# Two attention passes and an expert layer: the way from the first pass to the second is moved onto TensorE, and four orders of work are changed

## The chip, the cores and the metric

One NeuronCore of a Trainium2 chip runs the whole kernel. The metric is the device time of one execution in microseconds; of several executions the median is given.

## What is computed

The reference is a cross-attention of 64 sequences of 64 tokens with 128 features, and then a block of self-attention and a mixture of 8 experts. In the second part the two outer axes change places: what was the sequence becomes the batch.

```
x1  = x + Attn1(LN(x), ctx)             # 16 heads of 8; scores + decay by distance; softmax; wo, bo
src = LN(x1)                            # [64, 64, 128]; attention below runs over axis 0
a   = LN(src + Attn2(src)) * g1 + b1    # 16 heads of 8; softmax over axis 0
m   = sum over the 2 best of 8 experts of share * (relu(a @ w1[e].T + b1[e]) @ w2[e].T + b2[e])
out = x1 + LN(a + m) * g2 + b2
```

## The kernel before, in words

The 4096 tokens are 32 tiles (NT) of 128 rows. The first attention pass ("phase 0") takes tiles of two sequences each. The second ("phase 1") takes tiles of two columns of the transposed axes. Then 71 tiles (NM) of tokens, packed by expert, go through the experts, and a last stage combines, normalises and writes.

**A pass** is `run_attention(phase, step)`. Every engine walks the same steps k and in step k does its share for several tiles at once, each at its own distance from k; each engine's instructions run strictly in the order of the text. The distances that matter here are these. TensorE in step k does the scores of tile k (L1107, `scores`), the transposition of the attention output of tile k-3 (L1145), that of the input rows of tile k+3 (L1157), the K projection of tile k+2 (L1170), in the second pass the transposition of the normalised rows of tile k-7 (L1175) for the gate, the weighted sum of V of tile k-2 (L1195), the V and Q projections of tile k+2 (L1206, L1208), and the transpositions of the probabilities of tile k-1 (L1212) around the output projection of tile k-3 (L1232). `keep_warm` (L1072) is matmuls on ones, for the clock alone. ScalarE in step k copies the transposed probabilities of tile k-2 (L422), then waits for all of ps_y's transpositions of the step (L430 and below), then copies them out: attention output (L436), in the second pass the gate's tokens (L442), inputs (L448). Then come the exponentials of tile k-1 (L454), the first pass's normalised input rows (L462), the normalised output rows of tile k-6 (L469), and Q and V (L483, L490). VectorE adds the residual of tile k-4 to the projection (L839), takes its statistics, adds decay or takes maxima, and widens K (L886). GpSimd has the inverse square roots (L565, L567), the splitting of the expert weights in two (L583, L585), the residual's own bias (L594), and the subtraction of the maximum in the first pass (L619).

**Between the passes** the normalised rows of a tile (`res[:, p % 4, 1, :]`, from L469) go to `src_all` by two DMAs from SBUF to SBUF (`hand_over`, L257), which change the axes. All but two of these 64 are issued by SyncE in its step p+5; the second halves of the last two tiles are issued by ScalarE. The rows before normalisation go to `scratch` in HBM (L300), behind them in the same queue; VectorE at L839 overwrites a slot of `res` only when the store of four tiles earlier has landed. SyncE's same step then loads a piece of expert weights (L314) and of the experts' bias b1 (L315). The second pass begins with TensorE's transposition of `src_all` (L1157), which waits for all 64 hand-over DMAs; every tile of the second pass is transposed again there and copied by ScalarE (L448).

The experts' bias b1 gets the first layer norm's beta folded in: `shift_b1` (L1087, three matmuls of 512 columns for an expert, into ps_s or ps_pt) and `add_b1` (L809, one VectorE addition for an expert). The first of these additions has this wait, before the expert's own:

```
if e == 0:
    dve.wait_ge(const2_in, 16 * (NT + 1))    # all 32 pieces of b1, and b2
```

Experts 0 and 1 come at the end of VectorE's steps 34 and 35 of the first pass, the other six behind the pass. There are 6 steps of lead (k = -6 to -1) and 6 behind tile 31 in the first pass.

**The experts' stage.** While the second pass ends, GpSimd scatters tokens into `packed` by indirect DMA (`scatter`, L549, two for a tile of 128 tokens). Those of tiles 24 to 31 (16 scatters) come later: six at once behind the pass, ten between the results of the expert tiles 1 to 13, one behind each that is no multiple of four. In step k TensorE transposes tile k+1 (L1274), multiplies by w1 (L1283 to L1285), transposes (L1293), multiplies by w2 (L1308, L1309); VectorE adds the second bias (L989), takes the rows' places (L997) and stores (L1001), and GpSimd scatters the results of tile k-2 (L638). VectorE at L997 and L1001 waits for the results of four tiles earlier to have landed (`y_out`). Between the loads of tiles 40 to 47 SyncE reloads the residual, 8 DMAs of 256 KB from `scratch` to `x_all` (L373). These are read behind the experts (L1031).

**The last stage** works by 8 groups of four tiles: multiply by the shares (L526), add (L1055), statistics, normalise (L536), multiply by the gain and add the residual (`scale_and_add`, L1042 and L1044), and two DMAs of output from SyncE (L402).

## Time and profile before

| what | value |
|---|---|
| time of three executions | 593.7, 594.76, 596.16 us; median 594.76 |
| the profiled execution's own time | 596.07 us |
| its span | 594.2 us (1.9 us lie around it) |
| busy: TensorE matmul, VectorE, ScalarE, GpSimd | 504.6, 490.6, 388.4, 343.7 us |
| TensorE's granted clock, mean over the span | 0.935 of full speed |
| DMA moved | 42.67 MB, 72 GB/s in the mean |

Busy shares are means over stages with different limits. So the trace is read stage by stage. In a pass, the distance between two starts of the scores is the time of one step; in the experts' stage the distance between two starts of L1274 is the time of one tile. "Idle before" in square brackets says how long the engine stood still before an instruction, and what ended that. In the chain, each piece is only the part of an instruction in which it alone held up the end.

### The profile page before, as it was taken

To read this page: it belongs to the slowest core of one execution; us is meant where nothing else is said; L and a number is where in the kernel's file an instruction comes from. 1 tells how busy PE (TensorE), PEld (TensorE's weight loads), DVE (VectorE), ACT (ScalarE), POOL (GpSimd) and SP (SyncE) were. 2 spreads that over 40 slices of the span, in tenths; PEclk is the share of its full clock that TensorE was granted. 3 is DMA by queue.
4 is the path that set the end of the run, shared out by engine and by line. 5 is a ranking of instruction groups with operands and counts; after the bars stand their busy time and mean duration, and the time that the engine had idled before them with its cause. 6 is when DMAs were issued, how large, how long until landed. Compare 5 with 4: busy or idle time off the path is not lost.

```text
span 594.2 us, 18245 instructions
## 1 busy us (share of the span) xinstructions
PE 504.6 (85%) x6064; PEld 418.8 (70%) x6064; DVE 490.6 (83%) x1408; ACT 388.4 (65%) x881; POOL 343.7 (58%) x479
## 2 busy tenths in 40 slices
PE   8999899999987899999999976879999989996000
PEld 7687677777765687777787765768998879895000
DVE  3799789998864798889999986769998879898694
ACT  3789789989842688888888862324444434442893
POOL 3488869888861014238677878767544334444252
PEclk9999899999998999999999995889999999999555
DMA  5702423332221000001111112222232532221573
GB/s 160 195 20 79 116 58 89 84 92 84 77 78 35 2 1 17 15 20 48 45 41 34 52 41 67 60 69 78 83 85 57 143 106 62 59 61 36 178 177 71
DMA packets 58266, 42.67 MB, mean 72 GB/s; under 512 B 7504, under 2 KB 52688, under 8 KB 58176
## 3 DMA queue, kind: packets, MB, share of 16 engines
q1 hardware_dynamic: 53148, 32.31, 20.5%
q0 software_dynamic: 4320, 8.89, 4.7%
q8 instruction: 52, 0.85, 0.6%
q10 hardware_dynamic: 708, 0.30, 0.3%
q14 instruction: 38, 0.31, 0.2%
HBM read 23.22 MB, written 14.07 MB: 63 GB/s over the span
## 4 chain that ended last, share of the span: by engine, by line
PE 44%; POOL 19%; ACT 9%; issue 9%; DVE 9%; DMA 7%; SPq 1%; ACTq 1%; DVEq 0%; POOLq 0%
POOL prob L619 8%; PE ps_s L1107 6%; PE ps_pt L1212 6%; ACT prob L454 4%; DMA results<-probt,xs_place 4%; PE ps_pt L1293 4%; POOL w_split L585 3%; PE ps_s L1283 3%; PE ps_o L1309 2%; PE ps_y L1309 2%; PE ps_s L1285 2%; PE ps_s L1284 2%; PE ps_o L1195 2%; PE ps_o L1308 2%; PE ps_y L1308 2%
## 5 line engine op out<-in xcount | busy, mean ns | idle before, releaser
L638 POOL DMA_INDIRECT results<-probt,xs_place x71 | 68.9, 971 | 80.3 <-DVE probt L1001 70.8
L1212 PE MATMUL ps_pt<-shapes,prob 128*128 128x128 f32 x512 | 79.3, 279 | 9.0 <-ACT prob L454 6.8
L553 POOL DMA_INDIRECT packed<-x_all,slot_u x64 | 63.1, 986 | 34.6 <-issue 14.0
L512 ACT ACTIVATE h_hi<-ps_pt 128x512 fp32r<-128x512 f32 x71 | 42.5, 598 | 53.6 <-PE ps_pt L1293 53.6
L619 POOL TENSOR_TENSOR prob<-prob,neg_max 128x1024 f32<-128x1024 f32 x32 | 60.9, 1902 | 22.6 <-DVE neg_max L920 22.6
L454 ACT ACTIVATE prob<-prob 128x1024 f32<-128x1024 f32 x64 | 67.9, 1062 | 7.9 <-POOL prob L619 7.8
L1195 PE MATMUL ps_o<-vb,probt 128*64 128x18 f32 x2048 | 71.3, 212 | 2.1 <-ACT probt L422 1.0
L1107 PE MATMUL ps_s<-kx,q_sb 64*64 64x256 f32 x1024 | 70.6, 391 | 1.1 <-DVE prob L923 1.1
L422 ACT ACTIVATE probt<-ps_pt 128x1024 f32<-128x1024 f32 x64 | 65.5, 1024 | 8.9 <-PE ps_pt L1212 7.3
L1195 PEld LDWEIGHTS ps_o<-vb,probt 128*64 128x64 f32 x2048 | 65.0, 138 | 8.2 <-ACT probt L422 3.3
L1212 PEld LDWEIGHTS ps_pt<-shapes,prob 128*128 128x128 f32 x512 | 58.7, 142 | 15.7 <-ACT prob L454 15.3
L506 ACT ACTIVATE x_hi<-ps_in,columns 128x128 fp32r<-128x128 f32 x71 | 32.5, 457 | 44.7 <-PE ps_in L1274 44.7
L886 DVE SCALAR_TENSOR_TENSOR kx<-ps_qk,columns,shapes 128x512 f32<-128x512 f32 x64 | 47.5, 743 | 10.4 <-PE ps_qk L1170 6.3
L483 ACT ACTIVATE q_sb<-ps_in,bias_q,shapes 128x128 f32<-128x128 f32 x128 | 51.3, 455 | 7.2 <-PE ps_in L1208 7.1
L979 DVE SCALAR_TENSOR_TENSOR h_lo<-ps_pt,h_hi 128x512 fp32r<-128x512 f32 x71 | 48.8, 687 | 4.5 <-ACT h_hi L512 1.4
L877 DVE TENSOR_TENSOR prob<-ps_s,decay 128x1024 f32<-128x1024 f32 x32 | 39.2, 1225 | 15.5 <-PE ps_s L1107 15.3
L879 DVE TENSOR_REDUCE neg_max<-ps_s 128x16 f32<-128x1024 f32 x32 | 39.2, 1225 | 15.4 <-PE ps_s L1107 15.3
L974 DVE TENSOR_TENSOR probt<-ps_s,b_wide 128x512 f32<-128x512 f32 x71 | 48.4, 681 | 1.4 <-PE ps_s L1285 1.4
L1107 PEld LDWEIGHTS ps_s<-kx,q_sb 64*64 64x64 f32 x1024 | 33.6, 133 | 19.9 <-ACT q_sb L483 7.0
L1293 PE MATMUL ps_pt<-shapes,probt 128*128 128x128 f32 x284 | 43.3, 276 | 0.0
L1293 PEld LDWEIGHTS ps_pt<-shapes,probt 128*128 128x128 f32 x284 | 35.9, 142 | 9.6 <-issue 0.2
L923 DVE TENSOR_TENSOR prob<-ps_s,neg_max 128x1024 f32<-128x1024 f32 x32 | 38.5, 1202 | 0.0
(178 smaller groups left out, 1337.6 us busy)
## 6 DMA issues: line engine op xcount, KB each, us to landing
xs<-packed SPq DMA_DIRECT2D x71, 64.5 KB, 1.9
w_given<-in_expert_w SPq DMA_DIRECT2D x32, 128.0 KB, 2.5
ctx_in<-in_ctx SPq DMA_DIRECT2D x32, 64.0 KB, 3.1
b_wide<-in_b SPq DMA_DIRECT2D x32, 64.0 KB, 3.2
scratch<-res SPq DMA_DIRECT2D x32, 64.0 KB, 2.5
x_all<-x_all SPq DMA_DIRECT2D x32, 64.0 KB, 1.8
x_all<-scratch SPq DMA_DIRECT2D x8, 256.0 KB, 4.1
prob<-results SPq DMA_DIRECT2D x8, 256.0 KB, 3.3
```

The costliest lines, as they stand in the source:

```text
L422: nc.scalar.activation(probt[:, p % 2, :, :].rearrange("p h q -> p (h q)"), ps_pt[:, :], ACT.Copy).then_inc(att["pt_ready"], 1)
L454: nc.scalar.activation(a, a, ACT.Exp, scale=1.0 / ROOT).then_inc(att["probs_ready"], 1)
L483: line = nc.scalar.activation(q_sb[:, p % 4, half, :], ps_in[:, P:2 * P], ACT.Identity, bias=bias_q[:, phase, half:half + 1], scale=mask_q ...
L553: nc.gpsimd.indirect_dma_start(out=packed, out_offset=bass.IndirectOffsetOnAxis(ap=slot_u[:, c, q:q + 1], axis=0), in_=x_all[:, q, c, :], ...
L619: nc.gpsimd.tensor_tensor(a, a, neg_max[:, p % 2, :].unsqueeze(2).broadcast_to([P, H, S]), ALU.add).then_inc(att["shifted"], 1)
L638: nc.gpsimd.indirect_dma_start(out=results, out_offset=bass.IndirectOffsetOnAxis(ap=xs_place[:, p % 4, :], axis=0), in_=y_sb[:, p % 4, :], ...
L974: v.tensor_tensor(h_sb[:, p % 2, :], ps_s[:, F * (p % 2):F * (p % 2 + 1)], b1_wide[:, e, :], ALU.add).then_inc(moe["hb_ready"], 1)
L979: v.scalar_tensor_tensor(out=h_lo[:, p % 2, :], in0=ps_pt[:, F * (p % 2):F * (p % 2 + 1)], scalar=0.0, in1=h_hi[:, p % 2, :].bitcast(FP32) ...
L1107: m = nc.tensor.matmul(ps_s[q, 256 * c:256 * c + 256], q_sb[rows_of, p % 4, half, q], kx[rows_of, p % 3, :, q], start=True, stop=True)
L1195: m = nc.tensor.matmul(ps_o[64 * b:64 * b + 64, h * VW:(h + 1) * VW], probt[:, p % 2, h, 64 * b:64 * b + 64], vb[:, p % V_RING, b, h, :, : ...
L1212: m = nc.tensor.transpose(ps_pt[:, h * P:(h + 1) * P], prob[:, p % 2, 2 * h:2 * h + 2, :], ident[:, :])
L1293: m = nc.tensor.transpose(ps_pt[:, F * (p % 2) + c * P:F * (p % 2) + (c + 1) * P], h_sb[:, p % 2, c * P:(c + 1) * P], ident[:, :])
```

## The change

- The output rows of the first pass are transposed on TensorE nine steps behind (k-9), and ScalarE copies the result to `x_all[:, :, 1, 0:D]`. Each instruction writes 128 elements in each partition; its innermost index steps from tile to tile of `x_all`, 258 elements of 4 bytes. The second pass takes its projections from there: its own transposition (L1157) and copy (L448) are gone, as is TensorE's wait for the hand-over. The hand-over stays, for the residual; GpSimd waits for it in step 2 of the second pass, and SyncE issues all of it. The first pass has 10 steps behind tile 31 instead of 6.
- ScalarE in step k of both passes waits for that transposition too, before its copies.
- `shift_b1` and `add_b1`: expert 0, 1, 2 in VectorE's steps 32, 33, 34 of the first pass (TensorE's 31, 32, 33), experts 3 to 5 right behind, experts 6 and 7 in step -2 of the second pass. The scores of the second pass still wait for all eight. The wait for `const2_in` stays in front of expert 0.
- `keep_warm` in ps_y at the end of the first pass is gone; in the second pass it runs in steps -2 and -1 instead of -3 to 0.
- Two scatters instead of six stand ahead of the experts' results; fourteen are between them.
- The residual comes in 16 DMAs of 128 KB, one in every other tile from 38 to 68.
- In the last group the gain and residual are applied in two halves, and the output of each half is issued by SyncE and ScalarE, one DMA each.

```
-            for n in range(-6, NT + (9 if phase else 6)):
+            for n in range(-6, NT + (9 if phase else 10)):
...
+        def behind(phase):
+            return 7 if phase else 9
         def b1_shift(e):
-            return (ps_s, ps_pt)[e // 2 % 2][:, F * (e % 2):F * (e % 2 + 1)]
+            return (ps_s[:, 0:F], ps_s[:, F:2 * F], ps_in[:, :])[e % 3]
...
+        def last_out(eng, c):
+            out_v = out.rearrange("i (r c) d -> c i r d", c=2)
+            for half in range(2):
+                tiles = slice(NT - 4 + 2 * half, NT - 2 + 2 * half)
+                eng.wait_ge(moe["o_done"], NT // COMBINE + half)
+                eng.dma_start(out_v[c, :, tiles, :], src_all[64 * c:64 * c + 64, tiles, :]).then_inc(out_done, 16)
...
                     hand_over(sp, p, 0)
-                    if p < NT - 2:
-                        hand_over(sp, p, 1)
+                    hand_over(sp, p, 1)
...
-                    if N1 + 8 <= p < N1 + 16:
-                        n, c = (p - N1 - 8) // 2, p % 2
-                        sp.dma_start(x_all[c * 64:c * 64 + 64, 8 * n:8 * n + 8, 0, 0:D], s_v[c, :, 8 * n:8 * n + 8, :]).then_inc(x1_read[n], 16)
+                    if N1 + 6 <= p < N1 + 38 and p % 2 == 0:
+                        n, c = (p - N1 - 6) // 4, p // 2 % 2
+                        sp.dma_start(x_all[c * 64:c * 64 + 64, 4 * n:4 * n + 4, 0, 0:D], s_v[c, :, 4 * n:4 * n + 4, :]).then_inc(x1_read[n // 2], 16)
...
                 if so_far(k + 4, phase):
-                    act.wait_ge(att["in_done"], so_far(k + 4, phase))
+                    act.wait_ge(att["in_done"], min(so_far(k + 4, phase), NT))
                 if so_far(k - 2, phase):
                     act.wait_ge(att["ot_done"], so_far(k - 2, phase))
-                if phase == 1 and so_far(k - 6, phase) > NT:
-                    act.wait_ge(att["tok_done"], so_far(k - 6, phase) - NT)
+                if so_far(k - behind(phase) + 1, phase):
+                    act.wait_ge(att["tok_done"], so_far(k - behind(phase) + 1, phase))
...
+                p = k - 9
+                if phase == 0 and live(p, phase):
+                    nc.scalar.activation(x_all[:, :, 1, 0:D].rearrange("p n (c w b) -> p w b c n", c=2, b=2)[:, p, :, :, :],
+                                         ps_y[:, P:2 * P].rearrange("p (b c n) -> p b c n", b=2, c=2), ACT.Copy).then_inc(att["tok_ready"], 1)
...
                 p = k + 3
-                if live(p, phase):
+                if phase == 0 and live(p, phase):
...
-                    pool.wait_ge(att["in_done"] if phase else att["xn_ready"], p + 1)
+                    if p == NT:
+                        for n in range(4):
+                            pool.wait_ge(handed[n], 2 * 16 * NT // 4)
+                    if phase == 0:
+                        pool.wait_ge(att["xn_ready"], p + 1)
...
-            for n in range(6):
+            for n in range(2):
                 scatter(*next(later))
...
-                if phase == 0 and k in (NT + 2, NT + 3):
-                    add_b1([k - NT - 2])
+                if phase == 0 and NT <= k < NT + 3:
+                    add_b1([k - NT])
+                if phase == 0 and k == NT + 3:
+                    add_b1([3, 4])
+                if phase == 0 and k == NT + 4:
+                    add_b1([5])
+                if phase == 1 and k == NT - 2:
+                    add_b1([6, 7])
...
-            add_b1(range(2, N_EXP))
...
-            scale_and_add(NT // COMBINE - 1)
+            for half in range(2):
+                tiles = slice(NT - 4 + 2 * half, NT - 2 + 2 * half)
+                z = src_all[:, tiles, :]
+                dve.wait_ge(moe["z_norm"], NT - 2 + 2 * half)
+                v.tensor_tensor(z, z, ln2[:, 0:1, :].broadcast_to([P, 2, D]), ALU.mult).then_inc(moe["z_gain"], 1)
+                dve.wait_ge(moe["z_gain"], NT // COMBINE + half)
+                v.tensor_tensor(z, z, x_all[:, tiles, 0, 0:D], ALU.add).then_inc(moe["o_done"], 1)
...
-                    nc.tensor.transpose(ps_y[:, 2 * P:3 * P], a, ident[:, :]).then_inc(att["in_done"], 1)
+                if phase == 0 and live(p, phase):
+                    pe.wait_ge(att["xn_ready"], p + 1)
+                    nc.tensor.transpose(ps_y[:, 2 * P:3 * P], xn[:, p % 2, :], ident[:, :]).then_inc(att["in_done"], 1)
...
-                p = k - 7
-                if phase == 1 and live(p, phase):
+                p = k - behind(phase)
+                if live(p, phase):
                     pe.wait_ge(att["y_ready"], p + 1)
-                    nc.tensor.transpose(ps_y[:, P:2 * P], x_all[:, p - NT, 0, 0:D], ident[:, :]).then_inc(att["tok_done"], 1)
+                    a = x_all[:, p - NT, 0, 0:D] if phase else res[:, p % 4, 1, :]
+                    nc.tensor.transpose(ps_y[:, P:2 * P], a, ident[:, :]).then_inc(att["tok_done"], 1)
...
+                if phase == 0 and NT - 1 <= k < NT + 2:
+                    shift_b1([k - NT + 1])
+                if phase == 0 and k == NT + 2:
+                    shift_b1([3, 4, 5])
+                if phase == 1 and k == NT - 2:
+                    shift_b1([6, 7])
```

## Rows read from the trace of the kernel before

**Rows 1.** The page, the chain that ended last: its shares by line.

```profile
POOL prob L619 8%; PE ps_s L1107 6%; PE ps_pt L1212 6%; ACT prob L454 4%; DMA results<-probt,xs_place 4%; PE ps_pt L1293 4%; POOL w_split L585 3%; PE ps_s L1283 3%; PE ps_o L1309 2%; PE ps_y L1309 2%; PE ps_s L1285 2%; PE ps_s L1284 2%; PE ps_o L1195 2%; PE ps_o L1308 2%; PE ps_y L1308 2%
```

**Rows 2.** The chain, second pass: start us, us, what.

```profile
283.32 1.02 PE ps_s L1107 x16
...
288.33 1.02 PE ps_s L1107 x16
...
313.68 1.02 PE ps_s L1107 x16
...
318.96 1.02 PE ps_s L1107 x16
...
333.98 1.02 PE ps_s L1107 x16
...
338.99 1.02 PE ps_s L1107 x16
```

**Rows 3.** The timeline, ScalarE in one step of the second pass.

```profile
285.40 0.45 ACT L442 ACTIVATE tok_t<-ps_y,columns 128x128 f32<-128x128 f32 x1
...
285.74 0.28 ACT L448 ACTIVATE xt<-ps_y 128x128 f32<-128x128 f32 x1
285.90 1.07 ACT L454 ACTIVATE prob<-prob 128x1024 f32<-128x1024 f32 x1
```

**Rows 4.** The timeline, first pass: the scores of tile 15 and of tile 31.

```profile
87.88 0.66 PE L1107 MATMUL ps_s<-kx,q_sb 64*64 64x256 f32 x8
...
162.59 0.88 PE L1107 MATMUL ps_s<-kx,q_sb 64*64 64x256 f32 x12
```

**Rows 5.** The timeline: a GpSimd copy whose writes lie 129 elements apart.

```profile
178.99 0.30 POOL L623 COPY x_all<-shapes 128x64 f32<-128x64 f32 x1
```

**Rows 6.** The timeline from the first pass's last scores to the second's start.

```profile
170.59 0.29 DVE L839 TENSOR_TENSOR res<-ps_qk,x_all 128x128 f32<-128x128 f32 x1 [1.06 <-PE ps_qk L1232]
...
172.10 0.49 ACT L469 ACTIVATE res<-res,rs_b 128x128 f32<-128x128 f32 x1
...
175.19 0.69 DVE L814 TENSOR_TENSOR b_wide<-ps_s,b_wide 128x512 f32<-128x512 f32 x1 [0.51 <-DMA b_wide<-in_b]
...
177.08 0.29 DVE L839 TENSOR_TENSOR res<-ps_qk,x_all 128x128 f32<-128x128 f32 x1 [1.20 <-DMA scratch<-res]
...
179.37 0.49 ACT L469 ACTIVATE res<-res,rs_b 128x128 f32<-128x128 f32 x1 [3.08 <-DVE rs_b L902]
...
185.22 0.30 PE L1157 MATMUL ps_y<-shapes,src_all 128*128 128x128 f32 x1 [3.64 <-DMA src_all<-res]
...
186.21 0.45 PE L1157 MATMUL ps_y<-shapes,src_all 128*128 128x128 f32 x1
```

**Rows 7.** The timeline, start of the experts: GpSimd's first result, VectorE's waits.

```profile
386.24 0.95 POOL L638 DMA_INDIRECT results<-probt,xs_place  x1 [0.30 <-issue]
...
388.57 0.16 DVE L997 TENSOR_TENSOR xs_place<-xs,shapes 128x1 uint32<-128x1 f32 x1 [3.08 <-DMA results<-probt,xs_place]
...
398.46 0.35 DVE L965 SCALAR_TENSOR_TENSOR x_lo<-ps_in,columns,x_hi 128x128 fp32r<-128x128 f32 x1 [1.26 <-issue]
```

**Rows 8.** The timeline, experts: transpositions of tiles 6, 10, 39, 47 and 70.

```profile
384.25 0.30 PE L1274 MATMUL ps_in<-shapes,xs 128*128 128x128 f32 x1
...
398.96 0.30 PE L1274 MATMUL ps_in<-shapes,xs 128*128 128x128 f32 x1 [0.50 <-DVE x_lo L965]
...
464.02 0.28 PE L1274 MATMUL ps_in<-shapes,xs 128*128 128x128 f32 x1
...
485.58 0.30 PE L1274 MATMUL ps_in<-shapes,xs 128*128 128x128 f32 x1 [1.09 <-DVE x_lo L965]
...
536.87 0.27 PE L1274 MATMUL ps_in<-shapes,xs 128*128 128x128 f32 x1
```

**Rows 9.** The timeline, the last group: residual addition and the two output DMAs.

```profile
587.98 0.69 DVE L1044 TENSOR_TENSOR src_all<-src_all,x_all 128x512 f32<-128x512 f32 x1
588.70 1.25 SPq L402 DMA_DIRECT2D out<-src_all  x2
```

More of the change, by code:

```diff
@@ L399, in _ @@
                     results_in(g + 4)
-                sp.wait_ge(moe["o_done"], g + 1)
-                for c in range(2):
-                    sp.dma_start(out_v[c, :, g * COMBINE:(g + 1) * COMBINE, :],
-                                 src_all[64 * c:64 * c + 64, g * COMBINE:(g + 1) * COMBINE, :]).then_inc(out_done, 16)
-            sp.wait_ge(out_done, 2 * 16 * NT // COMBINE)
+                if g < NT // COMBINE - 1:
+                    sp.wait_ge(moe["o_done"], g + 1)
+                    for c in range(2):
+                        sp.dma_start(out_v[c, :, g * COMBINE:(g + 1) * COMBINE, :],
+                                     src_all[64 * c:64 * c + 64, g * COMBINE:(g + 1) * COMBINE, :]).then_inc(out_done, 16)
+            last_out(sp, 0)
+            sp.wait_ge(out_done, 2 * 16 * (NT // COMBINE + 1))
         @block.scalar
@@ L467, in step @@
                     act.wait_ge(att["y_shift"], p // 2 + 1)
+                    if phase == 0 and p >= 4:
+                        act.wait_ge(att["tok_done"], p - 3)
                     z = x_all[:, p - NT, 0, 0:D] if phase else res[:, p % 4, 1, :]
                     nc.scalar.activation(z, res[:, p % 4, 0, :], ACT.Identity, bias=rs[:, 2:3], scale=rs[:, 1:2]).then_inc(att["y_ready"], 1)
-                    if p == NT - 1:
-                        for n in (p - 1, p):
-                            act.wait_ge(att["y_ready"], n + 1)
-                            hand_over(act, n, 1)
                 p = k + 2
@@ L538, in _ @@
                     shared(g + AHEAD)
+            last_out(act, 1)
         @block.gpsimd
@@ L640, in expert_step @@
                         in_=y_sb[:, p % 4, :], in_offset=None).then_inc(y_out[p % 4], 16)
-                    if p % 4 and 3 * p // 4 < TOP * (NT - T1 - 4) - 6:
+                    if p % 4 and 3 * p // 4 < TOP * (NT - T1 - 4) - 2:
                         scatter(*next(later))
@@ L1028, in _ @@
             for n in range(4):
-                dve.wait_ge(x1_read[n], 32)
+                dve.wait_ge(x1_read[n], 64)
                 x1 = x_all[:, 8 * n:8 * n + 8, 0, 0:D]
@@ L1137, in step @@
                 bank_free(att["ot_ready"], so_far(k - 3, phase))
-                bank_free(att["in_ready"], so_far(k + 3, phase))
-                if phase == 1 and so_far(k - 7, phase) > NT:
-                    bank_free(att["tok_ready"], so_far(k - 7, phase) - NT)
+                bank_free(att["in_ready"], min(so_far(k + 3, phase), NT))
+                bank_free(att["tok_ready"], so_far(k - behind(phase), phase))
                 p = k - 3
@@ L1147, in step @@
                 p = k + 3
-                if live(p, phase):
-                    if phase == 0:
-                        pe.wait_ge(att["xn_ready"], p + 1)
-                        a = xn[:, p % 2, :]
-                    else:
-                        if p == NT:
-                            for n in range(4):
-                                pe.wait_ge(handed[n], 2 * 16 * NT // 4)
-                        a = src_all[:, p - NT, :]
-                    nc.tensor.transpose(ps_y[:, 2 * P:3 * P], a, ident[:, :]).then_inc(att["in_done"], 1)
+                if phase == 0 and live(p, phase):
+                    pe.wait_ge(att["xn_ready"], p + 1)
+                    nc.tensor.transpose(ps_y[:, 2 * P:3 * P], xn[:, p % 2, :], ident[:, :]).then_inc(att["in_done"], 1)
                 bank_free(att["y_read"], so_far(k - 3, phase))
@@ L1203, in step @@
                         pe.wait_ge(att["v_ready"], 2 * p)
+                    if p == NT:
+                        pe.wait_ge(moe["b1_ready"], 6)
                     for b in range(2):
@@ L1245, in step @@
                     bias_rows()
-                if phase == 0 and k in (NT + 1, NT + 2):
-                    shift_b1(range(2 * (k - NT) - 2, 2 * (k - NT)))
-                if phase == 0 and k in (NT - 1, NT):
-                    keep_warm(ps_y, 3)
+                if phase == 0 and NT - 1 <= k < NT + 2:
[4 more added lines that the diff above has]
+                    shift_b1([6, 7])
             run_attention(0, step)
-            shift_b1(range(4, N_EXP))
             pe.wait_ge(zero_ready, 3)
```

19 lines of the change are left out of this document (11 added, 8 removed).

## The prediction

> **What bounds the kernel now.** I read the chain that ended last first, for its shares by line [rows 1]. No engine holds it throughout: GpSimd's subtraction of the maximum (L619) leads because of the first pass, then come TensorE's lines of both passes and of the experts, and the landing of result scatters with 4%. So each stage has its own limit, and I read each by its period.
>
> Second pass: the chain between two starts of the scores shows a step of 5.01 us, and 5.28 us in every fourth, which also has the ranks of the router [rows 2]. The chain runs through one loop: scores, TensorE's small transpositions, ScalarE's copies (which wait for the last of these), exponential, transposition of the probabilities, scores. The timeline shows the copies' price in it by their starts: the gate's tokens hold the exponential back by 0.34 us, the copy of the inputs by 0.16 us [rows 3].
>
> First pass: 16 intervals between the scores of tiles 15 and 31 take 74.71 us, 4.67 us each [rows 4]. It has no transposition for which ScalarE waits behind the K projection, and is the shorter for it.
>
> Between the passes: the timeline shows three waits. VectorE's first addition of b1 waits for the last b1 piece until 175.19; its last residual addition waits for a store until 177.08; TensorE waits 3.64 us for the hand-over until 185.22 [rows 6].
>
> Experts: 23 tiles between the transpositions of tiles 47 and 70 take 51.29 us, 2.23 each. The four intervals from tile 6 to 10 take 14.71 us and the eight from 39 to 47 take 21.56 us [rows 8]. In the first of these stretches GpSimd issues its first result only at 386.24, busy without a pause until then, and VectorE stands 3.08 us for its landing [rows 7].
>
> **The change part by part.**
>
> *First pass, plus 3.1 us.* Each step from the ninth gets a TensorE transposition and a ScalarE copy, and ScalarE's copies now wait for that transposition, which stands behind the K projection. That closes the second pass's loop in the first pass, with a plain copy in the place of the gate's tokens: 5.01 - (0.34 - 0.16) = 4.83 us for a step, 0.16 more than 4.67 [rows 2 to 4]. Over the 16 intervals of rows 4 that is 2.6 us; of the six affected intervals before them I count half, 0.5 us, since the trace's first pass has longer steps there that may hide it. GpSimd and VectorE have more room than 0.16 us in it only if the steps even out, so zero is the lower bound. The strided copy itself is not in the trace. Below, it is a plain copy, 0.16 us [rows 3]. Above, by GpSimd's copy with writes 129 elements apart, 0.30 us for 64 elements [rows 5], it is 0.60 us for 128, which makes the step 5.27 us and the term 13.2 us over 22 intervals. I take the plain copy: it is the same engine, the same source and the same number of elements, and GpSimd's row holds a fixed part that doubling counts twice.
>
> By the Trainium skill (Advanced Engine Details and Errata, SBUF Cachelines) an access that moves to another 16-byte line each time pays a penalty, and this copy's writes all do. The page gives no figure; its time would be that of the rival on the copy below, and no row of ScalarE here shows such a write.
>
> *Between the passes, plus 3.3 us.* The hand-over leaves the path; that is the intended gain. But the first addition of b1 moves from VectorE's step 34 to the end of step 32, and its wait for all of b1 moves with it. The last piece is issued in SyncE's step 31, behind the rows of tile 26, and none of that moves. So the wait still ends at 175.19, and VectorE, which would take the residual of tile 29 at 170.59, takes it behind the addition at 175.88, 5.3 us late [rows 6]. Behind it in line: TensorE's step 33 waits for that read before the K place and the new transposition, ScalarE's step 33 waits for that transposition, and behind it stand the rows of tile 27 (L469), 172.10 before, about 177.0 now (4.9 later). SyncE stores them behind two hand-overs, and the residual addition of tile 31, which waited for this store until 177.08, is at 182.0; the rows of tile 30 go from 179.37 to 184.3. Then tiles 28 to 31 are transposed and copied in turns, since ps_y holds one. A turn is 0.99 us (two starts of L1157 with a copy between, 185.22 and 186.21) [rows 6]: 184.3 + 4 x 0.99 = 188.3 us for the first K projection, against 186.3 us right behind the transposition at 186.21. That is 2.0 us. The second pass's step -2 then also has the shifts of experts 6 and 7, formerly done under the hand-over's landing, and the scores wait for VectorE's two additions, 2 x 0.69 = 1.4 us [rows 6]; the transposition that is gone gives 0.1 back. The removed and moved `keep_warm` I cost at nothing: one triple less stands in front of the scores, but a colder clock may take that back. SyncE's two more hand-overs (the last tiles' second halves) lie on nobody's path: GpSimd needs them only in step 2. Lower bound: if the wait costs nothing, the 4.9 us are gone and the term is -1.6. Upper: the shifts run at the low clock and cost twice, +5.
>
> *Second pass, minus 6.2 us.* Transposition L1157 and copy L448 leave the loop. What such a step costs, the trace shows: step 29 has neither (no tile left), but has ranks; it takes 5.01 us where step 25 with both takes 5.28 [rows 2]. So 0.28 us for each of the 22 steps 7 to 28. The six before are held by VectorE and TensorE together; nothing counted. VectorE's routing is next in line; bounds 3 and 7 us.
>
> *Start of the experts, minus 4.5 us.* GpSimd has four scatters fewer before its first result, so tile 0's result goes out before 384 instead of at 386.24, and the 3.08 us and what follows from them go. The stretch is 14.71 - 4 x 2.23 = 5.8 us too long [rows 8]; VectorE's load of expert numbers in it, 1.26 us [rows 7], stays. The four scatters come back between tiles 14 to 18, hidden beside TensorE as long as GpSimd keeps up. Bounds: 3.1 (the wait alone) and 5.8.
>
> *Residual in 16, minus 2.6 us.* The eight tiles cost 21.56 - 8 x 2.23 = 3.7 us too much [rows 8]: eight 256 KB reads stand in front of result and tile transfers. Halves in every other tile halve both the wait and the rate. I keep 1.1 us; bounds 0 and 3.7.
>
> *End, minus 1.3 us.* The second half's addition takes half of 0.69 us, and so does its multiplication, together 0.7 sooner; the second output DMA no longer follows the first on SyncE, half of 1.25 us [rows 9]. Bounds 0.7 and 2.
>
> **Sum:** 3.1 + 3.3 - 6.2 - 4.5 - 2.6 - 1.3 = -8.2 us. Against the profiled execution's 596.07 us that is 587.9 us; the median of the three, 594.76, is 1.3 below it, and I predict from the median: **586.6 us**.
>
> **Rivals.**
>
> *The wait for b1 costs nothing* (the pieces land earlier, or what stands behind it had slack). For it: in the trace VectorE idled only 0.51 us for it. Against it: it stood two steps later. The term becomes -1.6: 581.7 us. Chance 0.15.
>
> *The strided copy is dear, a little.* At 0.34 to 0.45 us, the price of the gate's tokens and their full duration [rows 3], the first pass's step is 5.0 to 5.1 us, 4 to 6 us more: 590 to 592. Chance 0.12.
>
> *Slower: the strided copy is dear.* Its place is ScalarE, between the transposition and the exponential of each of 22 steps of the first pass. The other terms sum to -11.3 us, so it decides from a step of 4.67 + 11.3 / 22 = 5.18 us, a copy of 0.51 us. At 0.60 (rows 5, doubled) the time is 596.7, no change: chance 0.06. At 0.90 us the step is 5.57 and the sum +8.5: 603.3 us, chance 0.06. For it: writes 258 elements apart. Against: the engine is ScalarE, and its plain copies and the gate's tokens of the same size hold the next instruction back by 0.16 and 0.34 us only [rows 3].
>
> *The change does less than it says.* VectorE's routing holds the second pass at -3 us, and the reads of 128 KB delay results as much as before: 592.4 us. Chance 0.14.
>
> **How the numbers follow.** My forecast has 0.47, with a range of its own of 583 to 590. About 0.5% is what a measurement of this kernel can tell from no change: 591.8 to 597.7. Faster: 0.47 + 0.15, most of the mild copy (0.10) and half of the lesser change (0.08), 0.80; slower 0.07; no change 0.13. The range 579.5 to 592.5 holds the forecast, the first two rivals and half of the last.
>
> **What would show it.** First pass: scores every 4.83 us from step 9; a period over 5.1 and a long ScalarE copy say the copy is dear. Between: VectorE idle about 5 us before its first addition of b1, released by the DMA, in step 32; the second pass's first K projection about 25.7 us behind the first pass's last scores (186.3 - 162.6 = 23.7 now) would confirm the term, under 22 would refute it. Second pass: 4.73 us a step. Experts: no interval over 3.1 us between tiles 6 and 10 and GpSimd's first result before 384 in the old trace's time. Residual: the tiles 38 to 68 at about 2.27 us. The prediction is wrong if the first pass's step stays 4.67, or if the b1 wait is absent.

## The result, and the profile after

| kernel | median of its runs | profiled execution | its span | ratio to before, 95% interval |
|---|---|---|---|---|
| before | 594.35 us (4 runs) | 596.07 us | 594.2 us | |
| after | 600.8 us (600.46 to 601.33, 4 runs) | 600.49 us | 598.7 us | 1.0113 [1.0087, 1.014] |

The changed kernel is slower by 1.1%, where 1.4% less time was forecast (586.6 us). The spans of the two profiled executions differ by 4.5 us, the medians by 6.5. The page's shares show where to look first: in the chain GpSimd fell from 19% to 5%, TensorE rose from 44% to 55% and plain "issue" from 9% to 11%. And the clock row, the 40 equal slices with the granted clock in tenths, has a dip (slices 13 and 14) where the passes meet; in the kernel before slice 13 had an 8 and slice 14 a 9. The dip two thirds on, at the experts' start, is in both.

The page of after, part 2 (clock) and part 4 (chain):

```profile
PEclk9999999999996799999999995699999999999555
...
PE 55%; DVE 11%; issue 11%; ACT 9%; DMA 6%; POOL 5%; SPq 1%; DVEq 0%; ACTq 0%; POOLq 0%
```

Cut at the landmarks that the prediction used, the two executions compare so. Each interval runs between the starts of the scores of two tiles (0 to 31, first or second pass) or of the transpositions of two expert tiles.

| stretch | before, us | after, us | difference |
|---|---|---|---|
| first pass, scores of tiles 9 to 31 | 107.19 | 110.14 | +2.95 |
| first pass's last scores to second's first | 29.14 | 39.10 | +9.96 |
| second pass, 32 scores | 151.70 | 148.05 | -3.65 |
| last scores to experts' tile 6 | 40.82 | 41.14 | +0.3 |
| tiles 6 to 10 | 14.71 | 9.93 | -4.8 |
| tiles 10 to 39 | 65.06 | 68.63 | +3.6 |
| tiles 39 to 47 | 21.56 | 17.87 | -3.7 |
| tile 70 to the end | 57.33 | 57.55 | +0.2 |

(The rest, the start and tiles 47 to 70, gives 0.4 us back.) One row decides the sign: between the passes the change was to cost 3.3 us and cost 10.0.

These are two single executions. How far one stretch varies in the same code can be read from the experiments below. Four profiles have the old first pass (before, e2, e8, e9): their stretch from tile 9 to 31 takes 104.2 to 107.2 us. The three of them without the early wait have 28.7 to 29.5 us between the passes. The second pass is steadier: 151.7 to 151.9 us in these four, 148.1 to 148.8 in the four that have the changed kernel's (after, e1, e5, e6).

The timeline of after, between the passes: the last scores of the first pass and the DMA of the last b1 piece; VectorE (L832 is the addition of b1, L857 the residual); TensorE's shifts (L1126 to L1128) and transpositions of finished rows (L1200); ScalarE (L486 the normalised rows, L451 the strided copy); the second pass's first K projection (L1194) and scores:

```profile
165.29 1.09 PE L1136 MATMUL ps_s<-kx,q_sb 64*64 64x256 f32 x16
...
174.93 0.43 SPq L324 DMA_DIRECT2D b_wide<-in_b  x1
...
177.91 0.69 DVE L832 TENSOR_TENSOR b_wide<-ps_s,b_wide 128x512 f32<-128x512 f32 x1 [5.30 <-DMA b_wide<-in_b]
178.52 0.28 DVE L857 TENSOR_TENSOR res<-ps_qk,x_all 128x128 f32<-128x128 f32 x1
...
178.86 0.47 PE L1200 MATMUL ps_y<-shapes,res 128*128 128x128 f32 x1 [4.22 <-DVE res L857]
...
179.85 0.48 ACT L486 ACTIVATE res<-res,rs_b 128x128 f32<-128x128 f32 x1
...
184.61 0.77 PE L1126 MATMUL ps_s<-w_split,ln_b_wide 128*128 128x512 f32 x1
184.99 0.29 DVE L857 TENSOR_TENSOR res<-ps_qk,x_all 128x128 f32<-128x128 f32 x1 [1.09 <-PE ps_qk L1259]
...
187.82 0.40 PE L1128 MATMUL ps_in<-w_split,ln_b_wide 128*128 128x512 f32 x1
188.06 0.28 PE L1200 MATMUL ps_y<-shapes,res 128*128 128x128 f32 x1
...
188.45 0.41 ACT L451 ACTIVATE x_all<-ps_y 128x128 f32<-128x128 f32 x1 [3.86 <-PE ps_y L1200]
188.65 0.47 ACT L486 ACTIVATE res<-res,rs_b 128x128 f32<-128x128 f32 x1
189.32 0.30 PE L1200 MATMUL ps_y<-shapes,res 128*128 128x128 f32 x1 [0.98 <-ACT res L486]
189.93 0.47 ACT L486 ACTIVATE res<-res,rs_b 128x128 f32<-128x128 f32 x1
...
194.38 0.44 PE L1200 MATMUL ps_y<-shapes,res 128*128 128x128 f32 x1 [0.92 <-ACT x_all L451]
194.95 0.41 ACT L451 ACTIVATE x_all<-ps_y 128x128 f32<-128x128 f32 x1 [0.95 <-PE ps_y L1200]
...
196.87 0.77 PE L1194 MATMUL ps_qk<-x_all,w_t 128*128 128x128 f32 x2 [2.04 <-issue]
...
204.39 1.09 PE L1136 MATMUL ps_s<-kx,q_sb 64*64 64x256 f32 x16
```

Read it from the top. VectorE stands 5.30 us for the last b1 piece, as forecast, and TensorE's transposition stands 4.22 us for VectorE's residual behind it. The rows of tile 27 (179.85) follow as forecast. The residual of tile 31 (184.99) comes 19.7 us behind the last scores, where the forecast's 182.0 is 19.4. It comes for another reason, though: the forecast let it wait for the store of tile 27's rows, and here it waited for the output projection (L1259). Then comes what was not forecast: from 184.61 to 188.06 TensorE does nine shift matmuls, and the first transposition of the next step stands behind them. ScalarE waits 3.86 us for it before any copy, and so before the rows of tile 29. Behind that each tile takes a turn of 1.2 to 1.36 us, and behind the last copy 1.5 us pass before the K projection.

The windows of after, TensorE alone (columns: window, its length, busy time and instructions, granted clock as a share of full speed, DMA share, GB/s), show the other half of it:

```profile
165.00:178.00 13.00, 8.27 (x115) 0.97 0.29 77
178.00:184.00 6.00, 4.74 (x40) 0.50 0.09 25
184.00:188.00 4.00, 3.81 (x11) 0.58 0.06 18
```

While VectorE waited, TensorE had no work either (8.27 us busy of 13; the standstill of 4.22 us ends at 178.86), and then it was granted the lower of its two levels, 1.2 of 2.4 GHz. The shifts of experts 3 and 4 start 0.43 us apart, the last two of expert 5, 0.23. In the kernel before, the clock was 1.00 from 162 to 185 us, and 0.76 for the seven us behind, when the second pass's first projections already ran.

The timeline of after, last group, and below it SyncE's last two waits (waiting queue and line, releaser: us in total, times, longest):

```profile
591.87 1.39 SPq L271 DMA_DIRECT2D out<-src_all  x2
591.88 1.52 ACTq L271 DMA_DIRECT2D out<-src_all  x2
592.21 0.42 DVE L1097 TENSOR_TENSOR src_all<-src_all,x_all 128x256 f32<-128x256 f32 x1
```

```profile
SPq L60 <- PEq L60: 3.4, 1, 3.4
SPq L60 <- DMA out<-src_all: 1.8, 1, 1.8
```

VectorE's last addition ended 594.2 - 588.67 = 5.5 us before the end [rows 9] and now ends 598.7 - 592.63 = 6.1 us before it: it is done sooner, and the end isn't. L60 is the program's closing; its wait for the other engines' sequencers, put down to TensorE's (PEq), was 2.1 us before.

### The profile page after: what moved, and what is told of

It reads as the page before. It is cut to its first block, busy times and chain, and to the rows that moved or that the text cites. A ratio compares the mean times of both kernels' runs of the same rounds, so it can differ in the third digit from the quotient of the medians.

```text
span 598.7 us, 18297 instructions
## 1 busy us (share of the span) xinstructions
PE 508.4 (85%) x6040; PEld 420.5 (70%) x6040; DVE 496.1 (83%) x1410; ACT 391.1 (65%) x881; POOL 343.2 (57%) x479
## 4 chain that ended last, share of the span: by engine, by line
PE 55%; DVE 11%; issue 11%; ACT 9%; DMA 6%; POOL 5%; SPq 1%; DVEq 0%; ACTq 0%; POOLq 0%
PE ps_s L1136 8%; PE ps_pt L1239 7%; PE ps_o L1220 5%; PE ps_pt L1321 4%; ACT prob L469 3%; PE ps_s L1311 3%; PE ps_o L1337 3%; PE ps_y L1337 2%; DMA results<-probt,xs_place 2%; PE ps_s L1313 2%; PE ps_s L1312 2%; POOL packed L567 2%; PE ps_in L1103 2%; DMA ctx_in<-in_ctx 2%; PE ps_o L1336 2%
## 5 line engine op out<-in xcount | busy, mean ns | idle before, releaser
L1220 PE MATMUL ps_o<-vb,probt 128*64 128x18 f32 x2048 | 72.8, 214 | 0.6 <-ACT probt L433 0.4
L1220 PEld LDWEIGHTS ps_o<-vb,probt 128*64 128x64 f32 x2048 | 66.4, 140 | 7.5 <-ACT probt L433 4.5
L1239 PEld LDWEIGHTS ps_pt<-shapes,prob 128*128 128x128 f32 x512 | 57.5, 141 | 15.9 <-ACT prob L469 12.0
L447 ACT ACTIVATE ot_sb<-ps_y 128x128 f32<-128x128 f32 x64 | 17.8, 278 | 41.5 <-PE ps_y L1200 40.1
L579 POOL TENSOR_SCALAR rs_b<-mv_b 128x2 f32<-128x2 f32 x32 | 7.4, 230 | 63.8 <-DVE mv_b L881 63.6
```

The costliest lines, as they stand in the source:

```text
L1220: m = nc.tensor.matmul(ps_o[64 * b:64 * b + 64, h * VW:(h + 1) * VW], probt[:, p % 2, h, 64 * b:64 * b + 64], vb[:, p % V_RING, b, h, :, : ...
L1239: m = nc.tensor.transpose(ps_pt[:, h * P:(h + 1) * P], prob[:, p % 2, 2 * h:2 * h + 2, :], ident[:, :])
```

## The experiments

Theory before the first batch: the wait for all b1 pieces, moved ahead by two steps, is the bulk of the loss, directly and by the clock. Rivals: ScalarE's strided copy; the new place of the transposition; something in the three parts that have nothing to do with the passes. Every time is the median of its runs, with the ratio to the kernel before on the same chip (594.69 us for the first four, 594.14 for the next four, 594.04 for the last). The three batches ran on three chips, so between batches compare the ratios. A stage's length is that of the one profiled execution of each kernel.

**e1: its own wait for each expert.** The changed kernel, with a semaphore for each expert's four b1 pieces.

```
-                                 ...).then_inc(const2_in, 16)
+                                 ...).then_inc(b1_in[p // 4], 16)
-                    if e == 0:
-                        dve.wait_ge(const2_in, 16 * (NT + 1))
+                    dve.wait_ge(b1_in[e], 64)
```

> The changed kernel, but each expert's addition of b1 waits only for its own four pieces of b1 (a semaphore for each expert) instead of for all 32. Theory: VectorE's 5.3 us stand in step 32 and what hangs on it made most of the 10 us that the way between the passes lost. Then the stand is gone, the distance from the first pass's last scores to the second's first falls from 39.1 to about 33 us, and the time from 600.8 to about 595 us. Rival: the serial turns of transposition and copy at the end of the first pass set it, and they only wait in another place: the distance stays over 36 us and the time over 598 us.

Measured: 591.56 us (8 runs), 0.9951 [0.9924, 0.9977], so 9.2 us under the changed kernel. The stretch between the passes fell from 39.10 to 32.52 us, so 6.6 of the 9.2 us lie there; no run assigns the rest. The theory holds: one wait makes the difference between faster and slower.

**e2: the three parts without the new path.** The kernel before, with two scatters ahead of the results, the residual in 16 pieces and the end in halves.

```
-            for n in range(6):
+            for n in range(2):
                 scatter(*next(later))
-                    if N1 + 8 <= p < N1 + 16:
+                    if N1 + 6 <= p < N1 + 38 and p % 2 == 0:
...
+            last_out(act, 1)
```

> The kernel before with the three other parts alone: two scatters ahead of the results, the residual in 16 pieces, the end in halves; no transposition on the way between the passes. Theory: these are worth what the stages of the changed kernel show, -4.8 us at the start of the experts, about +3 us at tiles 17 to 23, -3.7 us at the residual, 0 at the end: together about -5 us, 589 to 590 us. Rival: they brought nothing and the experts' stage only moved by chance: 593 to 595 us.

Measured: 589.38 us (5 runs), 0.9907 [0.9876, 0.9938], as expected. These parts gain 5 us, so the new path as a whole, as written, with what it adds to the first pass and takes from the second, costs 600.8 - 589.4 = 11.4 us.

**e3: the transposition of finished rows first.** The changed kernel; L1200 and its wait are moved ahead of the wait for VectorE's residual and of the K projection.

```
+                p = k - behind(phase)
+                if live(p, phase):
+                    pe.wait_ge(att["y_ready"], p + 1)
+                    ...
                 bank_free(att["y_read"], so_far(k - 3, phase))
                 p = k + 2
```

> The changed kernel with TensorE's transposition of finished rows moved ahead of its wait for VectorE's residual read and ahead of the K projection, in both passes. Theory: in the first pass ScalarE's copies wait for this transposition, and the loop through it sets the step; it gets 0.22 us shorter and no longer hangs on the read: the first pass's step falls from 4.88 to about 4.7 us, the distance between the passes from 39.1 by 1 to 3 us. The second pass's step falls from 4.73 by up to 0.1 us before GpSimd's scatters begin. Rival: TensorE or ScalarE is simply full, so that the place of one transposition does not matter: steps stay at 4.88 and 4.73 us.

Measured: 595.12 us (10 runs), 0.9987 [0.9961, 1.0013]. The first pass's step (mean from tile 15 to 31) fell from 4.93 to 4.84 us, its most frequent steps from 4.89 to 4.67, and steps 7 to 17 of the second pass from 4.82 to 4.72: ScalarE's loop is shorter by the K projection. The stretch between the passes did not fall (39.60), against the expectation; the nine shifts stand ahead of the transposition in either place.

**e4: a plain copy.** The changed kernel with ScalarE writing 128 contiguous elements. Left out is the exchange of the two axes within the copy, so the second pass works on rows in another order.

```
-  nc.scalar.activation(x_all[:, :, 1, 0:D].rearrange(...)[:, p, :, :, :], ps_y[:, P:2 * P].rearrange(...), ACT.Copy)
+  nc.scalar.activation(x_all[:, p, 1, 0:D], ps_y[:, P:2 * P], ACT.Copy)
```

> The changed kernel with ScalarE's copy written in one piece of 128 elements to the tile's own place; the second pass then works on rows in another order than the reference's. It prices the strided write by itself. Theory: the copy falls from 0.41 to 0.28 us, but only 0.02 us of that hold the next instruction back; step of the first pass unchanged at 4.86 to 4.88 us, time within 1 us of the changed kernel's. Rival: the strided write is what lengthened the step: it falls to 4.7 us and the time by 4 us.

Measured: 599.08 us (6 runs), 1.0069 [1.0039, 1.0099]. The first two rows below are this kernel's copy and the exponential behind it on the timeline, the next two are the changed kernel's:

```profile
166.61 0.27 ACT L451 ACTIVATE x_all<-ps_y 128x128 f32<-128x128 f32 x1
166.76 1.06 ACT L468 ACTIVATE prob<-prob 128x1024 f32<-128x1024 f32 x1
```

```profile
167.10 0.42 ACT L451 ACTIVATE x_all<-ps_y 128x128 f32<-128x128 f32 x1
167.28 1.10 ACT L469 ACTIVATE prob<-prob 128x1024 f32<-128x1024 f32 x1
```

The strided copy runs 0.42 us instead of 0.27, but holds the exponential back by 0.18 us instead of 0.15; the prediction took 0.16. The mean step from tile 15 to 31 is 4.88 us without it, 4.93 with it in the changed kernel. These means hold single longer steps that differ from run to run (4.89 in e5 and e6, with the strided write). The most frequent step tells it more cleanly: 4.83 us here, the forecast's figure for a plain copy, and 4.89 in all four profiles with the strided one (after, e1, e5, e6). The rival is out: 0.06 us a step.

**e5: the shifts of experts 6 and 7 while ScalarE takes its turns.** e1, with each of them in its own step, 37 and 38, of the first pass instead of both in step -2 of the second.

```
-                if phase == 1 and k == NT - 2:
-                    shift_b1([6, 7])
+                if phase == 0 and k in (NT + 5, NT + 6):
+                    shift_b1([k - NT + 1])
```

> The changed kernel with each expert's own wait for b1 (as in e1_own_wait), and the shifts and additions of experts 6 and 7 taken out of step -2 of the second pass and put into steps 37 and 38 of the first, where TensorE waits in turn with ScalarE's copies. Theory: the six matmuls and two additions stood between the first K projection and the first scores (7.8 us there, 5.3 before the change) and now lie beside the turns: the distance from last to first scores falls from 32.5 to about 30 us, the time from 591.6 to about 589 us. Rival: the way from projection to scores is long for the low clock alone and keeps its 7.8 us; 591 us.

Measured: 589.72 us (6 runs), 0.9924 [0.9893, 0.9955]; the stretch is 28.75 us, 3.8 less than in e1. From the first K projection to the scores 5.20 us pass instead of 7.84, so the rival is out; the rest lies ahead of the projection.

**e6: the second pass without empty steps.** e1, starting the second pass at step -2 instead of -6.

```
-            for n in range(-6, NT + (9 if phase else 10)):
+            for n in range(-2 if phase else -6, NT + (9 if phase else 10)):
```

> The changed kernel with each expert's own wait for b1 (as in e1_own_wait), and the second pass begun at step -2 instead of -6 (steps -6 to -3 hold waits only, no work). Theory: the 1.5 us between the last copy of the first pass and the second's first K projection, which no wait explains, are TensorE's sequencer walking through these empty steps: about 1 us of it goes, distance 31.5 us. Rival: it is something else (fetching the next code): it stays at 32.5 us.

Measured: 592.33 us (10 runs), 0.9964 [0.9937, 0.9991]: the whole time shows nothing against e1. The stretch is 31.51 us against 32.52, a difference that two executions alone would not prove. The two chains do, first the changed kernel's (start, us, engine and buffer; "issue" is time in which nothing the profile shows was waited for), then this one's:

```profile
194.95 0.42 ACT x_all L451
195.37 1.50 issue
196.87 0.77 PE ps_qk L1194 x2
```

```profile
188.44 0.42 ACT x_all L452
188.86 0.35 issue
189.20 0.77 PE ps_qk L1194 x2
```

The gap between the last copy and the K projection is 1.5 to 1.6 us in all five kernels that have these steps (after, e1, e3, e4, e5) and 0.35 to 0.42 in all five that have not (e6, e7, e10 to e12). So four steps in which TensorE has only waits and no work cost it 1.1 us; what its sequencer does in that time isn't shown. The profiled execution was no faster than e1's, since its experts' tiles 14 to 24 took 26.32 us against 23.69; more on that below.

**e7: together.** The changed kernel with e1, e3, e5 and e6.

> All that has helped or should, in one: own wait for b1, the shifts of experts 6 and 7 in the turns, the second pass begun at step -2, and the transposition of finished rows ahead of the read and the K projection. Theory: the effects lie in different stages and add: distance 29 us, first pass 4.84 us a step, second pass 1.8 us shorter; 585 to 586 us, below the 589.4 us of the three parts without the transposition. Rival: the gains between the passes are one and the same slack, and it stays at 588 to 590 us.

Measured: 583.07 us (577.56 to 585.08, 5 runs), 0.9835 [0.9804, 0.9866]. The stretch between the passes is 26.35 us, and 27.1 to 28.2 in e10 to e12, which have the same code there: now it is clearly shorter than with the old hand-over (28.7 to 29.5). Against e2, which has only the three other parts, e7 gains another 0.7%, some 4 us. So with the four edits the new path is worth some 4 us, e3's shorter loop included.

**e8: the wait alone, in the kernel before.** VectorE waits for all b1 pieces at the end of its step 32; nothing else is changed.

```
+                if phase == 0 and k == NT:
+                    dve.wait_ge(const2_in, 16 * (NT + 1))
```

> The kernel before with one thing added: VectorE waits for all of b1 at the end of step 32 of the first pass, as in the changed kernel; the additions stay where they were. Theory: most of the loss between the passes needs the coupling of the change too (ScalarE's step waiting for a transposition behind VectorE's read). Without it only VectorE's own row of residuals is late: the distance goes from 29.1 to 32 or 33 us, not by 6.6. Rival: the wait alone costs its full 6.6 us: 35.7 us or more.

Measured: 599.85 us (2 runs), 1.0106 [1.007, 1.0142], the stretch 34.17 us. The timeline of e8 shows the wait ahead of the residual:

```profile
173.43 0.29 DVE L839 TENSOR_TENSOR res<-ps_qk,x_all 128x128 f32<-128x128 f32 x1 [5.55 <-DMA b_wide<-in_b]
```

So the wait by itself costs 5.0 us of path in the kernel that has neither these transpositions nor the early shifts: more than the theory's 3 to 4, less than the rival's 6.6. The lower clock is part of this price too. TensorE stood 3.66 us for the residual behind the wait, and its windows in e8 (columns as above) show what it was granted then, with the six shifts of experts 0 and 1 in that stretch:

```profile
173.00:178.00 5.00, 4.23 (x39) 0.50 0.07 21
```

e1 takes away 6.6 us, 1.6 more. The place for that is the shifts in front of the next transposition: from the transposition ahead of them to the one behind, 4.9 us pass in the changed kernel at the lower clock and 3.6 in e1. No kernel has the wait without the clock's fall, so how the 5.0 us split between the two stays open.

**e9: two of the three parts.** e2 with the end whole.

> The kernel before with two scatters ahead of the results and the residual in 16 pieces, but its end whole and issued by SyncE alone. It prices the end in halves beside e2_three_parts. Theory: the halves give back at the closing (SyncE's last wait there is 3.4 us with them, 2.1 us before) what VectorE and the second issue gain: the last wait is 2.1 us again, and the time is that of e2_three_parts, 589.4, within 1 us. Rival: the halves are worth the 1.3 us that they were to bring: 590.7 us.

Measured: 588.6 us (587.04 to 590.84, 6 runs), 0.9906 [0.988, 0.9932]; e2's is 0.9907. The halves bring nothing.

**e10: together, with a whole end. e11: together, all halves issued by SyncE.** Both are e7 with the last group's output changed: whole as in the kernel before, or

```
-            def last_out(eng, c):
+            def last_out(eng):
...
+                for c in range(2):
+                    eng.dma_start(...)
-            last_out(act, 1)
```

> e7_together with its end whole and issued by SyncE alone. Theory as for e9_two_parts: last wait 2.1 us, time within 1 us of e7_together's 583.1. Rival: 584.4 us.

> e7_together with the last group in halves, but all four output DMAs from SyncE. Theory: ScalarE's DMA so late is what lengthens the closing; without it the last wait is 2.1 us and the halves' 0.5 us of VectorE stay as a gain: 0.5 to 1 us under e7_together. Rival: smaller pieces are what lengthens it: the last wait stays at 3.4 us.

Measured: 584.57 us (4 runs), 0.9827 [0.9785, 0.987], and 583.01 us (4 runs), 0.9812 [0.9783, 0.9842]; e7 is 583.07. The three can't be told apart by time. The waits of SyncE in the last microseconds can, first e10's, then e11's:

```profile
SPq L60 <- PEq L60: 2.1, 1, 2.1
SPq L60 <- DMA out<-src_all: 1.9, 1, 1.9
```

```profile
SPq L60 <- PEq L60: 2.5, 1, 2.5
SPq L60 <- DMA out<-src_all: 1.5, 1, 1.5
```

With a whole end the closing wait is 2.1 us, with halves from SyncE 2.5, with halves of which ScalarE issues some 3.4 (after, e2, e7 and e12). By the times of its issues, this wait begins when SyncE's own DMAs have landed (595.3 in the changed kernel, whose SyncE issues two of the four), so it is longer where SyncE has fewer of them. It is not the length of the end. That is better taken from VectorE's last addition to the end of the span: 5.5 to 5.6 us in the four kernels with a whole end (before, e8, e9, e10), 6.0 to 6.1 in all with halves, e11 included. So the halves take some 0.5 us, whoever issues them. e11's theory is out, and its rival stands: the smaller pieces do it, not ScalarE. What VectorE finished earlier goes there.

**e12: together, with the scatters of the second pass spread.** e7; GpSimd scatters the tokens of tiles 0 to 19 two in every step, instead of four in two of four steps.

```
-                if phase == 1 and 0 <= q < T1 and q % 4 < 2:
-                    for n in (q + q % 4, q + q % 4 + 1):
-                        for c in range(TOP):
-                            scatter(n, c)
+                if phase == 1 and 0 <= q < T1:
+                    for c in range(TOP):
+                        scatter(q, c)
```

> e7_together with the scatters of tiles 0 to 19 in the second pass spread: two in every step instead of four in two of every four steps. Theory: GpSimd's four scatters of 5 us stand ahead of the next inverse square roots, VectorE waits for these, and the step stays at 4.85 us instead of 4.72 behind step 17: with two it falls to 4.72 to 4.77, the 14 intervals from 67.85 to about 66.5 us. Rival: VectorE's routing is what holds them: 67.8 us as it is.

Measured: 581.28 us (578.28 to 582.53, 4 runs), 0.9769 [0.9727, 0.9811], the fastest version. Its interval overlaps e7's, and of the 1.3 us expected in the steps from 17 on 0.4 came (67.48 against 67.85; 0.6 more in step 16, and 0.5 between the last scores and the experts' tile 6). The steps 16, 20, 24 and 28, which had the four scatters, are 1.6 us shorter together; others are longer by 0.6. Shown is what gave way. In the changed kernel's chain VectorE's routing, whose places (`slot_u`) the scatters need, and then the scatters stood before the scores:

```profile
314.13 0.15 DVE slot_u L749
...
317.72 0.96 POOL packed L567
...
318.98 0.95 POOL packed L567
...
320.29 0.73 POOL rs_b L581
321.04 0.42 DVE rs_b L920
...
321.73 1.14 DVE prob L941
...
323.01 1.09 PE ps_s L1136 x16
```

In e12's chain over the same 26 us (300 to 326) no scatter is left, and VectorE's routing and maxima hold the steps from 26 to 28, of 4.81 to 5.00 us:

```profile
320.23 0.18 DVE best L715
320.48 0.98 issue
321.46 0.18 DVE r_key L717
...
322.39 0.43 DVE pick L723
...
323.16 1.21 DVE neg_max L896
```

## Why the prediction was wrong, by its own steps

**First pass, +3.1:** the mechanism was right. Putting the transposition earlier makes the step shorter (e3), and with a plain copy the most frequent step is 4.83 us, the forecast's; the strided write adds 0.06 (e4). That 110.14 - 107.19 = +2.95 us comes so near is partly luck. The kernel before had a slow stretch from tile 9 to 15 in this execution (32.48 us; 29.31, 29.32 and 31.74 in e2, e8 and e9). Over the four profiles of either kind the term is some +4.3 us (105.8 to 110.1). By the Trainium skill (Advanced Engine Details and Errata, SBUF Cachelines) such a write pays a penalty. The traces agree, with 0.42 against 0.27 us for one copy.

**Between the passes, +3.3:** this term failed, with +9.96. Its first half was right: the wait (5.30 us) and its first victims. Tile 31's residual came at the forecast time by luck, behind the output projection and not behind the store. The term failed at "the rows of tile 30 go from 179.37 to 184.3. Then tiles 28 to 31 are transposed and copied in turns". Relative to the last scores, these rows were forecast at 21.7 us and came at 189.93 - 165.29 = 24.6, and the first K projection at 25.7 and came at 31.58. That is 5.9 us:
- 2.9 us: TensorE's nine shifts of experts 3 to 5 lie between the two transpositions for which ScalarE waits. The prediction followed what stood behind VectorE's wait, but not what had been moved into TensorE's queue, and it priced the low clock only as an upper bound.
- 1.5 us: four turns of 1.2 to 1.36 us, not 0.99. The price came from one turn with a transposition of 0.30 us and nothing else in it; the first turns here have the normalised rows (L486) in them, the last ones a transposition of 0.44 us.
- 1.5 us: the "issue" ahead of the K projection; 1.1 of it are the empty steps (e6).

From there to the scores 7.5 us passed, 6.6 were in the sum. All of it is undone by four edits that leave the idea as it was (e7: 26.35 us; 27.1 to 28.2 in e10 to e12).

The size of the wait itself has an experiment at either end: 5.0 us alone in the kernel before (e8), 6.6 with the early shifts behind it (e1), both with the fall of the clock. Its being the difference between gain and loss is shown. How the remaining stretch of e1 splits was measured for the shifts of experts 6 and 7 (3.8 us, e5) and the empty steps (1.1 in the chain, e6); that experts 3 to 5's place costs 2.9 is read from the timeline, and was not tried alone.

**Second pass, -6.2:** -3.65. The mechanism was right: six steps from tile 7 take 4.73 us each, which is the 4.73 forecast, and the first seven are unchanged. These six brought 1.7 us, as forecast. The failed step is "0.28 us for each of the 22 steps 7 to 28": from step 16 on only some steps got it. Steps 16, 20, 24 and 28 take 5.06 to 5.31 us, since GpSimd's four scatters of tokens delay its inverse square roots there, and through VectorE the scores; the prediction did not look at GpSimd's list. Steps 18, 22 and 26 take 5.00 us as before. In step 22 the chain runs through VectorE's routing, which the prediction had named as next in line. Both limits are there: spreading the scatters (e12, on e7's shorter loop) brought 1.0 us between the steps 7 and 31.

**Start of the experts, -4.5:** -4.8. Right. But "the four scatters come back between tiles 14 to 18, hidden" was not: tiles 14 to 24 took 22.06 us before and 25.90 after. In the changed kernel VectorE stands for results of four tiles earlier:

```profile
431.51 0.16 DVE L1020 TENSOR_TENSOR xs_place<-xs,shapes 128x1 uint32<-128x1 f32 x1 [2.09 <-DMA results<-probt,xs_place]
```

This stretch varies from run to run. The two profiles with six scatters ahead (before, e8) have 22.06 and 22.08 us; the twelve with two have 22.56 to 26.32, with a mean of 23.9. So some 1.9 us come back. That the moved scatters do it is argued, not shown: no kernel has them alone, and the residual's smaller DMAs are moved in the same twelve. The other 1.9 of after's 3.8 were not there in most executions.

**Residual, -2.6:** -3.7. Right, mis-sized by 1.1 us: the halves in every other tile cost nothing that the tiles show.

**End, -1.3:** +0.2. VectorE's last addition ended 0.3 us earlier behind tile 70, not 0.7: an addition or multiplication of half the size takes 0.42 us, not half of 0.69. From there to the end 6.1 us pass instead of 5.5, and e9 and e10 show no gain in time. The step that failed is "the second output DMA no longer follows the first on SyncE, half of 1.25 us": the end behind the halves is as long when SyncE issues all four (e11), so the issue on SyncE was not what it waited for. What in the smaller pieces takes the 0.5 us stays open.

**The rivals.** That the wait costs nothing was the opposite of the truth. The dear copy was measured and is out. The forecast held only one mechanism for a slower end, and it was the wrong one: the wait that it had itself found, with TensorE's queue behind it, was the way to 600 us, and its upper bound (+5) stopped at twice the shifts' time.

## What to carry to other kernels

When a wait moves ahead, list what stands behind it on every engine that it stops in turn, including the work that the same change puts there, and price that work at the clock that an idle TensorE is left with. A wait for the last of many pieces belongs at the last reader; a semaphore for each reader's own pieces was worth 9 us here, 6.6 of them where the wait had stood. After a loop is shortened, the next limit is found by asking each engine in turn, the one that only issues scatters too.

## What the runs showed of the hardware

- TensorE was granted 0.50 of full speed from 178 to 184 us and 0.58 from 184 to 188, behind a stretch of 13 us with 8.27 busy, at whose end it stood still for 4.22 us; a shift matmul then started every 0.43 us instead of 0.23. In e8 it was granted 0.50 for 5 us behind a standstill of 3.66 us. The fastest version has 1.00 up to 184 us and 0.79 behind.
- A ScalarE write of 128 elements, each 258 elements from the last, takes 0.42 us against 0.27 contiguous, yet holds the next instruction back by 0.18 against 0.15; the loop's step grew by 0.06.
- Four unrolled steps that hold only waits cost TensorE 1.1 us before its next matmul (1.50 against 0.35 us of "issue" in the chain).
- From VectorE's last addition to the end pass 5.5 us with two whole output DMAs and 6.1 with four halves, whether SyncE issues all four or ScalarE two of them.
